# Order and buffers of an edge stage, order of ScalarE in a node stage, and a packed gate product

### What does this kernel compute?

```python
def rgcn_gate_layer(x, row, col, edge_type, basis, att, gate_w, root, bias):
    w = jnp.einsum('rb,bio->rio', att, basis)          # 30 bases of 512x512
    x_j = x[col]
    for r in range(2):
        gate = jax.nn.sigmoid(x_j @ gate_w[r, :, 0])
        msgs.append(gate[:, None] * x_j @ w[r])
    msg = jnp.where((edge_type == 0)[:, None], msgs[0], msgs[1])
    return jax.ops.segment_sum(msg, row, num_segments=x.shape[0]) + x @ root + bias
...
x = x + layer2(relu(layer1(_layernorm(x))))
t = _layernorm(x)
hs = gelu(t @ sw1 + sb1)                                # 2 shared experts, 64 hidden each
logits = t @ gate_w.T + gate_b                          # 8 experts
probs = softmax(logits); cw = top 2 of probs
hr = gelu(t @ rw1 + rb1)                                # 8 routed experts, 64 hidden each
out = x + hs @ sw2 + sb2 + sum_e cw[e] * (hr[e] @ rw2[e] + rb2[e])
```

### What was edited?

Four pieces stand in one diff. The gathered rows get six buffers instead of four, and gathers go out three pairs ahead at the start. Of the edge statistics, the addition of the constant and the shift for two tiles go to VectorE, the power stays on GpSimd, behind the gathers; VectorE takes the moments last in its step. In SA, ScalarE normalises the tile two ahead before it evacuates the relation weights. The gate product keeps the high part of the gate weights in columns 0 to 7 and the low part in columns 8 to 15 of one stationary tile, so that each chunk needs two matmuls instead of three; VectorE adds the two column groups.

```diff
-        gx = sb("gx", [P, 4, H])
+        gx = sb("gx", [P, 6, H])
...
-                    wait(pool, s_xn, e - 3)
-                    pool.indirect_dma_start(out=gx[:, e % 4, :], out_offset=None, in_=x if pr.phase == SB else y1,
+                    wait(pool, s_xn, e - 5)
+                    pool.indirect_dma_start(out=gx[:, e % 6, :], out_offset=None, in_=x if pr.phase == SB else y1,
...
-            def edge_rstd(pr):
-                s = slice(pr.two, pr.two + 2)
-                pool.wait_ge(s_eag, pr.e + 2)
-                rstd_of(erstd[:, s, 0], enmr[:, s, 0], emv[:, s, 0], emv[:, s, 1], s_ers, Pos(pr.U), s_est)
+            def edge_root(pr):
+                r = erstd[:, pr.two:pr.two + 2, 0]
+                pool.wait_ge(s_ers, pr.U + 1)
+                pool.tensor_tensor(r, r, minus_half[:, 0:2], ALU.pow).then_inc(s_erp, 1)
 
             def ahead(phase, u):
                 a4, a5 = pair_at(phase, u + 4), pair_at(phase, u + 5)
+                if a5 and a5.u > 2:
+                    gather(a5)
                 if phase == SB and a4:
-                    edge_rstd(a4)
-                if a5 and a5.u > 1:
-                    gather(a5)
+                    edge_root(a4)
...
-            for u in range(2):
+            for u in range(3):
                 gather(Pair(SB, u))
...
                 if a1:
                     hi(a1)
+                if a2 and st.phase == SA:
+                    norm(a2)
                 c = w_step(st)
                 if c is not None:
                     w_evac(c)
-                if a2 and st.phase == SA:
-                    norm(a2)
...
-                product(bank[7][:, 0:n], lambda k: gwh[:, k, :], lambda k: gwl[:, k, :],
-                        lambda k: tth[:, s, k, 0:n], lambda k: ttl[:, s, k, 0:n], range(KC)).then_inc(s_lg, 1)
+                for k in range(KC):
+                    for part, t in enumerate((tth, ttl)):
+                        ins = pe.matmul(bank[7][:, 0:n], gwp[:, k, :], t[:, s, k, 0:n],
+                                        start=k + part == 0, stop=k + part == KC)
+                ins.then_inc(s_lg, 1)
...
                 for e in (pr.e, pr.e + 1):
                     dve.wait_ge(s_ebn, e + 1)
                     dve.bn_aggr(emv[:, e % 4, :], ebn[:, e % 4, :]).then_inc(s_eag, 1)
+                s = slice(pr.two, pr.two + 2)
+                dve.wait_ge(s_eag, pr.e + 2)
+                dve.tensor_scalar(erstd[:, s, 0], emv[:, s, 1], EPS, None, ALU.add).then_inc(s_ers, 1)
+
+            def edge_shift(pr):
+                s = slice(pr.two, pr.two + 2)
+                dve.wait_ge(s_erp, pr.U + 1)
+                dve.scalar_tensor_tensor(out=enmr[:, s, 0], in0=emv[:, s, 0], scalar=-1.0, in1=erstd[:, s, 0],
+                                         op0=ALU.mult, op1=ALU.mult).then_inc(s_est, 1)
...
                 if a2:
                     edge_same(a2)
+                if a3 and phase == SB:
+                    edge_shift(a3)
                 if a1:
                     edge_turned_lo(a1)
                 if u == 0:
                     y_out(Step(SA if phase == SB else SC, Pos(NT - 1)))
-                if a4 and phase == SB:
-                    edge_stats(a4)
                 if a2:
                     edge_lo(a2)
                 if a3:
                     edge_gate(a3)
+                if a4 and phase == SB:
+                    edge_stats(a4)
...
-            ROUTER = 13
+            ROUTER = 14
...
-                chain(dve.tensor_tensor(lg[:, 0:n, :], bank[7][:, 0:n * P].rearrange("p (j e) -> p j e", e=P)[:, :, 0:NE],
+                parts = bank[7][:, 0:n * P].rearrange("p (j k e) -> p j e k", k=P // NE, e=NE)[:, :, :, 0:2]
+                chain(dve.tensor_reduce(lgs[:, 0:n, :], parts, AX_X, ALU.add))
+                chain(dve.tensor_tensor(lg[:, 0:n, :], lgs[:, 0:n, :],
                                         gbias[:].rearrange("p (a e) -> p a e", a=1).to_broadcast([P, n, NE]), ALU.add))
```

More of the change, by code:

```diff
@@ L221, in gnn_moe_kernel @@
         cwt = sb("cwt", [P, 2, QT * P], F32R)
-        gwh = sb("gwh", [P, KC, P], F32R)
-        gwl = sb("gwl", [P, KC, P], F32R)
+        gwp = sb("gwp", [P, KC, P], F32R)
+        lgs = sb("lgs", [P, QT, NE])
         lgt = sb("lgt", [P, QT * P])
@@ L281, in gnn_moe_kernel @@
         s_ystore = [sem(f"y_stored{i}") for i in range(2)]
-        s_gx = [sem(f"gathered{i}") for i in range(4)]
+        s_gx = [sem(f"gathered{i}") for i in range(6)]
         s_est = sem("edge_stats_known")
@@ L302, in gnn_moe_kernel @@
         s_eag = sem("edge_mean_and_variance")
-        s_ers = sem("edge_rstd")
+        s_ers = sem("edge_variance_raised")
+        s_erp = sem("edge_rstd")
         s_dup = sem("repeats_counted")
@@ L721, in gather @@
                 for e, t in ((pr.e, 2 * pr.u), (pr.e + 1, 2 * pr.u + 1)):
-                    wait(pool, s_xn, e - 3)
-                    pool.indirect_dma_start(out=gx[:, e % 4, :], out_offset=None, in_=x if pr.phase == SB else y1,
+                    wait(pool, s_xn, e - 5)
+                    pool.indirect_dma_start(out=gx[:, e % 6, :], out_offset=None, in_=x if pr.phase == SB else y1,
                                             in_offset=bass.IndirectOffsetOnAxis(ap=dst_slot[:, t:t + 1], axis=0))\
-                        .then_inc(s_gx[e % 4], 16)
+                        .then_inc(s_gx[e % 6], 16)
             def scatter(pr):
@@ L836, in edge_xn @@
                         wait(act, s_est, pr.U + 1)
-                        act.activation(xn_e[:, s, :], gx[:, s, :], ACT.Identity, bias=enmr[:, s, :],
+                        act.activation(xn_e[:, s, :], gx[:, e % 6, :], ACT.Identity, bias=enmr[:, s, :],
                                        scale=erstd[:, s, :]).then_inc(s_xn, 1)
                     else:
-                        wait(act, s_gx[s], 16 * (e // 4 + 1))
-                        act.activation(xn_e[:, s, :], gx[:, s, :], ACT.Relu).then_inc(s_xn, 1)
+                        wait(act, s_gx[e % 6], 16 * (e // 6 + 1))
+                        act.activation(xn_e[:, s, :], gx[:, e % 6, :], ACT.Relu).then_inc(s_xn, 1)
             def edge_gated(pr):
@@ L1303, in edge_stats @@
                     s = e % 4
-                    wait(dve, s_gx[s], 16 * (e // 4 + 1))
+                    wait(dve, s_gx[e % 6], 16 * (e // 6 + 1))
                     wait(dve, s_xn, e - 3)
-                    dve.bn_stats(ebn[:, s, :], gx[:, s, :]).then_inc(s_ebn, 1)
+                    dve.bn_stats(ebn[:, s, :], gx[:, e % 6, :]).then_inc(s_ebn, 1)
                 for e in (pr.e, pr.e + 1):
@@ L1440, in _ @@
             for k in range(KC):
-                dve.tensor_copy(gwh[:, k, :], zeros[:, 0:P])
-                dve.tensor_copy(gwl[:, k, :], zeros[:, 0:P])
+                dve.tensor_copy(gwp[:, k, :], zeros[:, 0:P])
             for i in range(2):
@@ L1445, in _ @@
             link(ins)
-            link(dve.tensor_copy(gwh[:, :, 0:NE], gw[:]))
-            dve.tensor_tensor(gwl[:, :, 0:NE], gw[:], gwh[:, :, 0:NE].bitcast(F32), ALU.subtract)
+            link(dve.tensor_copy(gwp[:, :, 0:NE], gw[:]))
+            dve.tensor_tensor(gwp[:, :, NE:2 * NE], gw[:], gwp[:, :, 0:NE].bitcast(F32), ALU.subtract)
             dve.memset(cw3[:, :, 0:2, :], 1.0)
```

### Where does the old version spend its time?

How to read it: one execution, slowest core, us unless ns; L and a number is a source line. 1 busy time by engine, 2 the same in 40 slices (tenths; PEclk the granted TensorE clock), 3 DMA queues, 4 the chain that set the end, 5 groups by cost and what they waited for, 6 DMA issues and landing times. The chain is left out here.

```text
span 1828.4 us, 24688 instructions
## 1 busy us (share of the span) xinstructions
PE 1614.8 (88%) x7982; PEld 1271.0 (70%) x7982; DVE 911.4 (50%) x2116; ACT 724.4 (40%) x1168; POOL 545.7 (30%) x624
## 2 busy tenths in 40 slices
PE   3887788978888799999999924999999999999999
PEld 3554555757666577777888713887887888788887
DVE  4443444786664233333765525554655555455443
ACT  2333233445554122222565513434443444444342
POOL 3563111258885100000267633211221131122100
PEclk9999899989999799999999967999999999999999
DMA  8788978536665799998477661112211311221201
GB/s 252 219 235 153 269 232 232 186 117 140 112 117 83 216 280 277 279 277 261 155 163 132 115 161 69 69 70 92 115 70 74 134 69 69 102 105 69 79 26 41
DMA packets 72313, 270.45 MB, mean 148 GB/s; under 512 B 12532, under 2 KB 12532, under 8 KB 57122
## 3 DMA queue, kind: packets, MB, share of 16 engines
q1 hardware_dynamic: 51714, 223.82, 39.3%
q0 software_dynamic: 20512, 45.57, 13.7%
HBM read 179.82 MB, written 89.48 MB: 147 GB/s over the span
## 5 line engine op out<-in xcount | busy, mean ns | idle before, releaser
L796 POOL TENSOR_TENSOR zr<-zr,xr 128x2048 f32<-128x2048 f32 (+1 forms) x20 | 93.2, 4664 | 428.6 <-DMA xr<-in_x 428.6
L823 ACT ACTIVATE th<-bank 128x512 fp32r<-128x512 f32 x158 | 94.5, 598 | 231.2 <-PE bank L1039 210.0
L1019 PE MATMUL bank<-tth,w1h 128*128 128x512 f32 (+1 forms) x400 | 164.0, 410 | 0.0
L1280 DVE SCALAR_TENSOR_TENSOR tl<-bank,th 128x512 fp32r<-128x512 f32 x79 | 54.6, 692 | 209.7 <-ACT th L823 209.7
L1019 PE MATMUL bank<-ttl,w1h 128*128 128x512 f32 (+1 forms) x400 | 156.9, 392 | 0.0
L1019 PE MATMUL bank<-tth,w1l 128*128 128x512 f32 (+1 forms) x400 | 156.1, 390 | 0.0
L1019 PE MATMUL bank<-w2h,gtl 128*128 128x512 f32 x395 | 154.8, 392 | 0.0
L1019 PE MATMUL bank<-w2h,gth 128*128 128x512 f32 x395 | 154.7, 392 | 0.0
L1019 PE MATMUL bank<-w2l,gth 128*128 128x512 f32 x395 | 154.4, 391 | 0.0
L1019 PE MATMUL bank<-root1h,th 128*128 128x512 f32 x316 | 134.4, 425 | 16.3 <-DVE yout L1298 15.7
L723 POOL DMA_INDIRECT gx<-y,dst_slot x42 | 47.0, 1120 | 307.1 <-ACT xn_e L841 292.4
(11 more groups left out here) (200 smaller groups left out, 3904.5 us busy)
## 6 DMA issues: line engine op xcount, KB each, us to landing
basis_t<-in_gnn_basis SPq DMA_DIRECT2D x64, 896.0 KB
xin<-in_x SPq DMA_DIRECT2D x39, 512.0 KB, 6.0
y<-yout SPq DMA_DIRECT2D x39, 512.0 KB
xin<-y SPq DMA_DIRECT2D x39, 512.0 KB, 5.6
z<-yout SPq DMA_DIRECT2D x39, 512.0 KB
zr<-z SPq DMA_DIRECT2D x19, 1024.0 KB, 4.8
xr<-in_x SPq DMA_DIRECT2D x19, 1024.0 KB, 6.8
out<-zr SPq DMA_DIRECT2D x19, 1024.0 KB, 3.9
```

Source lines behind the costliest of these rows:

```text
L796: pool.tensor_tensor(zq, zq, xr[:, q.mod(2), 0:n, :], ALU.add).then_inc(s_zx, 1)
L823: act.activation(th_a[:, s, :], tpb[s][:], f).then_inc(s_hi, 1)
L1019: ins = pe.matmul(out_ap, a(k), b(k), start=first, stop=last)
L1280: ins = dve.scalar_tensor_tensor(out=tl_a[:, s, :], in0=tpb[s][:], scalar=0.0, in1=th_a[:, s, :].bitcast(F32), op0=ALU.max, op1=ALU.subtract)
```

### How fast was the old version?

| | before |
|---|---|
| median of 3 runs | 1832.68 us (1831.2 to 1836.52) |
| the profiled execution | 1830.14 us |
| its span | 1828.4 us |
| TensorE busy | 1614.8 us (88%) |
| VectorE busy | 911.4 us (50%) |
| ScalarE busy | 724.4 us (40%) |
| GpSimd busy | 545.7 us (30%) |
| moved by DMA | 270.45 MB, 148 GB/s over the span |

### Did it help?

Change in run time: -3.0%.

| | before | after |
|---|---|---|
| median | 1833.78 us (1831.2 to 1836.52, 4 runs) | 1777.12 us (1775.19 to 1783.16, 4 runs) |
| ratio | | 0.9696, 95% interval 0.9669 to 0.9724 |
| span of the profiled execution | 1828.4 us | 1774.9 us |
| TensorE busy | 1614.8 us (88%) | 1599.1 us (90%) |
| GpSimd busy | 545.7 us | 513.1 us |

The kernel is 57 us (3.0%) faster; the forecast was 1764 us, with a range of 1742 to 1792. Four marks of TensorE cut both traces into stages: the first turn of an edge tile (end of SA), the first product with the second layer's root weights (SC begins), the first and the last up product of the expert part.

What follows compares the result with a forecast made beforehand. TensorE's program was taken to set the end nearly everywhere, with GpSimd bounding the edge stage; gains of 30 + 25 + 17 = 72 us, rounded down a little, gave 1764 us, range 1742 to 1792.

Steps and rivals of the forecast that it cites:

- The main cause: Before the first edge turn: normalising ahead of the weight evacuation removes TensorE's waits, up to 45 us, 30 us after DMA limits.
- The edge stage: Edge pairs, bounded by GpSimd: moving two shifts and one addition takes 1.4 us from some 18 full pairs, 25 us.
- The expert stage: Mixture of experts, TensorE 99% busy: four matmuls fewer in each of 20 groups, 80 x 0.216 = 17 us.
- the failed sentence: Expert part: the added reduction lies on the router's chain, which has slack behind the down products, so it costs nothing.
- The strongest way to the other side: VectorE and GpSimd waiting in order add 1.5 us per edge pair, DMA-bound SA gains nothing: 1848 us; slower, chance 0.02.
- SC and SD: The stages from layer 2's first root product to the first up product: hardly move, 0 us.

### Why was the prediction right in the total, with one term wrong and one too high?

**The main cause.** ScalarE now normalises a node tile before it evacuates the relation weights, and TensorE hardly waits for it any more: its wait for the normalised tile fell from 64.0 us in 35 places to 24.2 us in 6. With this swap alone, on the kernel before, the time fell by 1.67% (ratio 0.9833, 0.9807 to 0.986), 30.4 us, of 3.04% for the whole change. I had forecast 30 us: up to 45 us of waits, less a part that full DMA engines would take back. Both parts of the mechanism came. The waits gave 39.8 us, and the wait behind the store of an output tile grew from 15.3 to 24.8 us, with the DMA engines at 94% (282 GB/s) where TensorE had no gap. But the 15 us that I took off for the DMA were worked out from no row, and 9.5 us were measured; that the difference came to 30 us is in part luck.

**The edge stage** was forecast at 25 us and gave 19.2 us by the marks, 0.99% when changed alone. That GpSimd bounded it was right, and it still does: a pair fell from 9.1 to 8.1 us and not to TensorE's own 7.4 us, since GpSimd needs 6.5 us of work and 1.7 us of gaps around its five instructions. My sum set the floor by TensorE and left those gaps out. (It also took 1.4 us per pair, where 8.9 less 7.4 us, and the work moved, are both 1.5 us.) Its second flaw was the size of the work moved. I took the shifts and the addition at their durations before, 1.5 us per pair. With only the orders and buffers changed, and all the statistics left on GpSimd, a shift already fell from 567 to 279 ns on average, while a gather grew from 1036 to 1224 ns, and that change gave half of the stage's gain (216.8 to 207.6 us), 3.9 us of it ahead of the first pair; the move to VectorE gave the other half (to 198.1 us). I had given the orders and buffers no share of the time.

**The expert stage** is the step that failed. I counted 80 matmuls at 0.216 us as 17 us, and said that the router's chain has slack behind the down products, so that the added reduction costs nothing. The stage became 3.5 us shorter, and with the packed product alone the kernel gained 0.32% (5.8 us, with 3.4 us in the stage). The chain had no slack: in the kernel before TensorE already waited 3.6 us in 11 places for VectorE to empty a bank behind that chain. With the gate product shorter, the down products come 0.86 us earlier in each group, but the exponential does not: it stands on ScalarE behind four normalisings (2.94 us) that wait for GpSimd's shift, and a table load (1.28 us). It started a median of 1.20 us after its input before, and 1.73 us after it now. So the wait grew to 15.2 us. Taking the exponential ahead of the normalisings removed the wait and made the stage 16.0 us shorter, 19.4 us shorter than with the old gate product; the wait that the old one had is at most 4.2 us of that (the swap was not run with it), so the matmuls get most of their forecast worth back. Half of the failed sentence stands: leaving the reduction out made the stage only 1.7 us shorter and the exponential no earlier, so the reduction was not the loss.

The table load is 1.28 us in the traces, twice in a group. The Trainium skill ("ScalarE activation tables: per-element evaluation and per-set limits", "What a function is on this engine") puts two functions of different sets one table load of 1283 ns apart; the trace agrees.

**The strongest way to the other side** was that VectorE and GpSimd, waiting for each other in order, would lengthen each pair, and that SA would be bound by its DMA and gain nothing. SA gained 32.4 us. VectorE did wait for GpSimd's power, 27.5 us in 18 places between 370 and 520 us, and GpSimd for VectorE's addition, 12.5 us in 3 places there. It did not lengthen the pairs (9.1 to 8.1 us), and TensorE's own waits at the edge turns of the first layer fell from 31.7 to 11.3 us.

**The sum.** I had added up 72 us, which is 1761 us, and rounded it to 1764 us; the spans differ by 53.5 us. Missing are 13.5 us in the expert stage, 5.8 us in the edge stage and 1.6 us in SC and SD, less 2.4 us that SA gave beyond its term. The measured 1777 us lies inside the range of 1742 to 1792 us because the range was wide enough for the failed term.

### What carries over to other kernels?

When the busiest engine waits for a producer, look at what stands ahead of that producer's instruction in its own order: two swaps of calls on ScalarE, one in the change and one in an experiment, were worth 30 us and 16 us, more than the removed matmuls (5.8 us) and the statistics moved from GpSimd (about 9.5 us) gave. Before you price removed matmuls at their issue time, look at the waits just behind them: a chain for which the busiest engine already waits, if only 0.8 us at most as here, has no slack, and it can keep the gain until what fixes its start is moved. For an engine that bounds a loop, add up its gaps as well as its work, and take a small instruction's duration from where it will stand, not from where it stood.

### What did the runs show of the hardware?

GpSimd's small instructions took longer while VectorE read two inputs from SBUF. The trace of the kernel before shows it on the same instruction, the shift of one column, twice in a row for two node tiles, together 0.84 us:

```profile
363.11 0.69 DVE L1340 TENSOR_TENSOR wrl<-wrl,wrh 128x512 fp32r<-128x512 f32 x1
363.32 0.84 POOL L678 TENSOR_SCALAR nmr<-mv,rstd 128x1 f32<-128x1 f32 x2
363.71 0.68 DVE L1283 TENSOR_TENSOR tl<-bank,th 128x512 fp32r<-128x512 f32 x1
```

The first (363.32 us) took 606 ns beside a VectorE instruction with both inputs in SBUF, and the second (363.90 us) 263 ns beside one with an input in PSUM, as long as with VectorE idle (264 ns on average). In the edge stage of that kernel the shift that stands beside the gate logit, two inputs in SBUF, took 766 to 781 ns in 20 pairs of 21, and in the first pair, with no gate logit beside it, 262 ns. Two inputs are not the only thing that lengthens it: the second shift of a pair took 381 to 387 ns in 18 pairs, beside the VectorE instruction that builds `same` and reads one input. On average over the stage a shift took 567 ns there, and 279 ns in the kernel that differs in buffers and orders, where VectorE was idle beside most of them; the power fell from 1033 to 722 ns and the addition from 384 to 231 ns. The Trainium skill ("SBUF — State Buffer", "Who interferes with whom") says that a VectorE instruction with two SBUF inputs contends with a GpSimd instruction that reads SBUF; the traces agree for the two-input instructions.

The instructions with which GpSimd issues gathers and scatters lengthened too. A gather took 1.47 us beside the split of the rows in the kernel with new buffers and orders alone, and 0.98 us with VectorE idle in the changed kernel. A scatter took 1.55 to 1.56 us there with VectorE idle, and 1.70 to 2.10 us in 14 cases beside the gate logit and the moments; in the kernel before the second scatter of a pair took 1.57 to 1.59 us in 13 cases beside the moments and the split of the rows. No experiment moved one such overlap alone, so that this is the same contention is not shown. What the 0.74 us of idle behind the power is stays open.
